# A new order of all steps, new first transfers and no filler products in a two-layer transformer kernel on eight cores

**Profiler page.** One profiled execution on the slowest core, in us unless ns is written; L12 is line 12 of the kernel. 1 busy time (PEld: TensorE's weight loads), 2 busy tenths in 40 slices (PEclk: granted clock), 3 DMA queues, 4 the chain that ended last, 5 costly groups with the idle time before them and its releaser, 6 DMA issues.

```text
span 347.5 us, 6290 instructions; the slowest of 8 cores (337.9 to 347.5 us)
## 1 busy us (share of the span) xinstructions
PE 296.3 (85%) x2108; PEld 231.3 (67%) x2108; DVE 199.2 (57%) x526; ACT 186.2 (54%) x452; POOL 83.8 (24%) x99
## 2 busy tenths in 40 slices
PE   0097999979999997899989979998989998986666
PEld 0097666646667765566769969997866665665556
DVE  2508884747567479535338984436666576415652
ACT  2200596768596778777621422525787787610221
POOL 1010897577575235200002300000000000000000
PEclk9998996989999999999999996659999999998987
DMA  6991110201021102000001060000000001010000
GB/s 152 227 265 61 31 32 15 64 18 30 3 76 51 57 2 62 3 28 20 19 31 62 0 193 20 1 2 30 2 0 18 26 8 32 17 32 0 0 0 17
DMA packets 10927, 14.83 MB, mean 43 GB/s; under 512 B 1936, under 2 KB 7184, under 8 KB 10896
## 3 DMA queue, kind: packets, MB, share of 16 engines
q1 hardware_dynamic: 10032, 12.85, 13.2%
q10 hardware_dynamic: 864, 1.57, 1.9%
HBM read 14.24 MB, written 0.18 MB: 41 GB/s over the span
## 4 chain that ended last, share of the span: by engine, by line
PE 66%; DVE 11%; DMA 7%; issue 6%; ACT 5%; SPq 2%; POOL 1%; DVEq 0%; ACTq 0%
PE pj_bank L989 11%; PE s_pair L956 10%; PE pj_bank L966 10%; PE pj_bank L815 5%; PE pj_bank L823 4%; PE pj_bank L817 4%; PE pj_bank L816 4%; DMA r_sb<-r_s 3%; DMA lnc<-rows 3%; PE pj_bank L1001 3%; ACT probs L1225 2%; PE pj_bank L1058 2%; PE pj_bank L1047 2%; PE pj_bank L882 2%; PE pj_bank L852 2%
## 5 line engine op out<-in xcount | busy, mean ns | idle before, releaser
L1452 DVE TENSOR_REDUCE negmax<-s_pair 128x2 f32<-128x1024 f32 x48 | 58.2, 1218 | 23.5 <-PE s_pair L956 23.3
L1225 ACT ACTIVATE probs<-s_pair,negmax 128x512 f32<-128x512 f32 x96 | 65.5, 690 | 4.8 <-DVE negmax L1452 4.4
L1235 ACT COPY pT<-pj_bank 128x512 f32<-128x512 f32 x88 | 49.3, 588 | 25.1 <-PE pj_bank L966 24.4
L966 PE MATMUL pj_bank<-ident,probs 128*128 128x128 f32 x384 | 54.5, 280 | 2.9 <-DVE oT L1479 0.9
L966 PEld LDWEIGHTS pj_bank<-ident,probs 128*128 128x128 f32 x384 | 42.0, 141 | 18.3 <-issue 14.1
L989 PE MATMUL pj_bank<-pT,v_sb 128*64 128x256 f32 x384 | 47.1, 388 | 0.0
L989 PEld LDWEIGHTS pj_bank<-pT,v_sb 128*64 128x64 f32 x384 | 25.8, 138 | 15.3 <-issue 3.0
L823 PE MATMUL pj_bank<-ident 128*128 128x128 f32 x180 | 26.8, 308 | 5.9 <-DVE rot_k L1443 1.8
L823 PEld LDWEIGHTS pj_bank<-ident 128*128 128x128 f32 x180 | 25.1, 221 | 7.7 <-DVE rot_k L1443 2.3
L1479 DVE TENSOR_TENSOR oT<-pj_bank,r_sb 128x256 f32<-128x256 f32 x24 | 10.2, 424 | 30.3 <-PE pj_bank L989 15.9
L956 PE MATMUL s_pair<-k_hi,q_hi 64*128 64x512 f32 x96 | 24.3, 501 | 1.1 <-ACT probs L1225 0.7
(11 more groups left out here) (188 smaller groups left out, 614.5 us busy)
## 6 DMA issues: line engine op xcount, KB each, us to landing
r_sb<-r_s SPq DMA_DIRECT2D x48, 64.0 KB, 2.6
stage<-w SPq DMA_DIRECT2D x11, 256.0 KB, 3.0
raw<-w ACTq DMA_DIRECT2D x6, 256.0 KB, 9.1
raw<-w SPq DMA_DIRECT2D x3, 384.0 KB, 11.1
wo<-wo SPq DMA_DIRECT2D x2, 512.0 KB, 7.9
rope_cs<-tables SPq DMA_DIRECT2D x1, 544.0 KB, 14.2
f<-f SPq DMA_DIRECT2D x2, 256.0 KB, 7.6
raw<-w SPq DMA_DIRECT2D x1, 512.0 KB, 12.8
```

What stands on the lines that cost most here:

```text
L966: ins = pe.transpose(pj("t", u, head, kk)[:, at_col:at_col + P], probs[:, u % 2, t, head, kt * P:(kt + 1) * P], ident[:, :])
L1225: act.activation(probs[:, u % 2, t, head, :], scores("sm", u, t)[:, head, :], ACT.Exp, bias=negmax[:, u % 2, t, head:head + 1], accum_out= ...
L1235: act.copy(pT[:, u % 2, head, 2 * kk:2 * kk + 2, :], pj("t", u, head, kk).rearrange("p (k q) -> p k q", q=W)).then_inc(S["pt_act"], 1)
L1452: dve.tensor_reduce(negmax[:, u % 2, t, :], scores("sm", u, t)[:, :, :], AX_X, ALU.max, negate=True).then_inc(S["max_made"], 1)
```

**Timings so far.**

- times of three runs: 348.5, 357.4, 357.28 us; median 357.28
- profiled execution: span 347.5 us on its slowest core, beside the lowest listed time of 348.5 us
- spans of the 8 cores: 337.9 to 347.5 us
- TensorE busy: 296.3 us (85%)
- VectorE, ScalarE, GpSimd busy: 199.2, 186.2, 83.8 us
- DMA: 14.83 MB, mean 43 GB/s

**Computes.**

```python
# layer 0
a = ln(x)*(1 + cond@g1_w + g1_b) + (cond@b1_w + b1_b)
x = attn(a, a, rope, sa_wq, sa_wkv) @ sa_wo + sa_bo + x
c = adaln(x, cond, ...same weights...)
x = attn(c, ln(context), rope, ca_wq, ca_wkv) @ ca_wo + ca_bo + x
x = gelu(adaln2(x) @ ff_w1 + ff_b1) @ ff_w2 + ff_b2 + x
# layer 1: scale, shift = split(cond@W + b); no rope; x = normalised(x)*(1+scale)+shift
x = attn(h, h, q1, k1, v1) @ o1_w + o1_b + x
x = attn(h2, context, q2, k2, v2) @ o2_w + o2_b + x
a, gate = split(h3 @ ff_w1 + ff_b1); x = a*gelu(gate) @ ff_w2 + ff_b2 + x
```

**Change tried.** Four things change. No `warm` step is left. Every other step has a new number. The first transfers are issued in a new order, x comes in a layout that needs no rearranging, the condition and the column tables come in one transfer (`small`), the row tables in one tensor. And where a step waits for several semaphores, the waits for a free buffer come first and those for the data last. The arithmetic of each step is the same.

```diff
-WARMS = 45
+WARMS = 0
 STARTS = {
-    "warm": (1, 2, 3, 4, 5, 7, 9, 12, 14, 16, 19, 21, 34, 37, 38, 40, 42, 43, 50, 197, 228, 330, 511, 725, 728,
-        730, 811, 814, 1092, 1094, 1096, 1099, 1101, 1106, 1111, 1113, 1116, 1120, 1122, 1132, 1134, 1136,
-        1139, 1141, 1146),
-    "whi": (6, 27, 30, 33, 36, 41, 79, 93, ...
+    "whi": (20, 13, 15, 26, 40, 29, 52, 90, ...
-    "ada": (24, 264),
+    "ada": (8, 86),
-    "ctxt": (46, 0),
+    "ctxt": (85, 313),
-    "norm": (8, 13, 423, ...
+    "norm": (3, 6, 434, ...
-    "turn": (29, 32, 474, ...
+    "turn": (23, 32, 473, ...
...
         @block.sync
             for c in range(2):
-                sp.dma_start(x_sb[...], x_rows[...]).then_inc(x_loaded[c], 16)
-            sp.dma_start(condT[:, :], cond_in).then_inc(cond_loaded, 16)
-            sp.dma_start(cols[0][:, :], colp[0]).then_inc(cond_loaded, 16)
+                sp.dma_start(x_sb[...], x_in[...]).then_inc(x_loaded[c], 16)
             sp.dma_start(source(1), w128[0][:, chunk_columns(1)]).then_inc(w_in[1], 16)
             sp.dma_start(rope_cs[:, :], tables).then_inc(rope_in, 16)
+            sp.dma_start(source(3), w128[0][:, chunk_columns(3)]).then_inc(w_in[3], 16)
+            sp.dma_start(bias_rows[...], row_in_[0:1, 0:6 * D].broadcast_to([P, 6 * D])).then_inc(rows_in, 16)
             sp.dma_start(ctx_sb[:, :], ctx_in).then_inc(ctx_loaded, 16)
-            sp.dma_start(lnc[...], rowp[0][...]).then_inc(ctx_loaded, 16)
-            sp.dma_start(cols[1][:, :], colp[1]).then_inc(rows_in, 16)
-            for li in range(LAYERS):
-                sp.dma_start(bias_rows[li][...], rowp[li][...]).then_inc(rows_in, 16)
+            sp.dma_start(lnc[...], row_in_[...]).then_inc(ctx_loaded, 16)
             sp.dma_start(raw_cols[...], w128[1][:, columns_of(1, "ada")]).then_inc(ada_in[1], 16)
-            sp.dma_start(wo[:, :, :], wo_in_[0]).then_inc(wo_in, 16)
-            sp.dma_start(f2[:, :, :], f2_in_[0]).then_inc(f2_in, 16)
...
         @block.scalar
-            act.dma_start(source(0), w128[0][:, chunk_columns(0)]).then_inc(w_in[0], 16)
             act.dma_start(raw_cols[...], w128[0][:, columns_of(0, "ada")]).then_inc(ada_in[0], 16)
-            for c in range(2, FIRST):
+            act.dma_start(small_sb[:, :], small_in_).then_inc(small_in, 16)
+            for c in (2, 0, 5, 4):
                 act.dma_start(source(c), w128[0][:, chunk_columns(c)]).then_inc(w_in[c], 16)
...
             def turn_probs(u, head, kk):
+                claim("t", u, head, kk)
                 pe.wait_ge(S["exp_made"], last("exp_made", [("exp", u, t, head) for t in range(GT)]))
-                claim("t", u, head, kk)
```

More of the change, by code:

```diff
@@ L120 @@
 TURNED_DVE = {(u, h, kk) for first, end, parts in TURNED_BY_VECTOR for u in range(first, end) for h, kk in parts}
-WARMS = 45
+WARMS = 0
 STARTS = {
-    "warm": (1, 2, 3, 4, 5, 7, 9, 12, 14, 16, 19, 21, 34, 37, 38, 40, 42, 43, 50, 197, 228, 330, 511, 725, 728,
-        730, 811, 814, 1092, 1094, 1096, 1099, 1101, 1106, 1111, 1113, 1116, 1120, 1122, 1132, 1134, 1136,
-        1139, 1141, 1146),
-    "wld": (66, 80, 94, 109, 154, 171, 293, 309, 357, 374, 471),
-    "whi": (6, 27, 30, 33, 36, 41, 79, 93, 144, 127, 271, 204, 347, 367, 460, 676, 698),
-    "wlo": (10, 31, 73, 69, 52, 58, 83, 97, 148, 130, 288, 215, 350, 371, 466, 680, 706),
-    "ada": (24, 264),
-    "vecs": (35, 270),
-    "cxl": (54, 710),
-    "ctxt": (46, 0),
[L135 to L163, removed]
[4 rows of a table removed]
[L168 to L193, removed]
[3 rows of a table removed]
[L197 to L200, removed]
[15 rows of a table removed]
[L216 to L231, removed]
-    "ctc": (707, 719, 735, 738, 1126, 1128),
-    "cout": (709, 721, 742, 747, 1129, 1130),
-    "gate": (763, 771, 760, 768, 790, 787, 785, 792, 1155, 1152, 1159, 1149),
-    "gelu": (778, 775, 764, 772, 793, 791, 788, 796, 1158, 1154, 1162, 1151),
-    "up": (1157, 1161, 1150, 1153),
-    "hid": (1160, 1163, 1164, 1156),
@@ new lines @@
+    "wld": (1, 7, 74, 97, 168, 116, 300, 180, 335, 371, 518),
+    "whi": (20, 13, 15, 26, 40, 29, 52, 90, 143, 109, 285, 148, 323, 360, 512, 661, 683),
+    "wlo": (24, 17, 19, 31, 45, 36, 69, 92, 162, 113, 296, 175, 333, 365, 515, 702, 690),
+    "ada": (8, 86),
+    "vecs": (14, 96),
+    "cxl": (2, 705),
+    "ctxt": (85, 313),
+    "ctxc": (89, 341),
+    "vt": (98, 725),
+    "vtc": (115, 732),
+    "kt": (134, 746),
+    "vw": (174, 123, 782, 786),
+    "vwc": (225, 149, 787, 791),
+    "ctxn": (54,),
@@ new lines @@
+    "krot": (141,),
+    "ksum": (145,),
+    "kswap": (155,),
+    "diag": (191,),
+    "ktc": (751,),
+    "f2l": (9, 781),
+    "wol": (5, 605),
+    "kw": (772, 758),
+    "kwh": (777, 764),
+    "kwl": (778, 768),
+    "wqt": (743, 734),
+    "wqc": (749, 738),
+    "norm": (3, 6, 434, 607, 712, 727, 760, 784, 1067, 1096),
+    "nrm": (21, 28, 467, 623, 721, 745, 774, 803, 1072, 1101),
+    "turn": (23, 32, 473, 628, 723, 750, 779, 806, 1073, 1102),
+    "shift": (27, 34, 481, 631, 726, 753, 783, 810, 1075, 1104),
@@ new lines @@
+    "high": (30, 37, 487, 634, 728, 754, 785, 814, 1076, 1105),
+    "low": (33, 41, 493, 636, 729, 755, 788, 817, 1077, 1106),
+    "root": (4, 10, 12, 18, 11, 16, 22, 25, 440, 444, 453, 461, 610, 613, 617, 620, 716, 717, 718, 720, 730,
+        733, 737, 740, 761, 762, 765, 771, 789, 792, 794, 798, 1068, 1069, 1070, 1071, 1097, 1098, 1099,
+        1100),
+    "bias": (43, 38, 470, 632, 722, 748, 775, 1074, 1103),
[4 rows of a table added]
+    "hi_k": (67, 104, 135, 172, 208, 237, 269, 302, 804, 866, 816, 898, 796, 812, 801, 848, 842, 830, 896,
+        834, 855, 836, 824, 827),
@@ new lines @@
+    "lo_k": (76, 107, 137, 179, 211, 240, 274, 311, 808, 870, 819, 902, 800, 815, 805, 849, 844, 833, 901,
+        837, 857, 840, 828, 831),
+    "rot_k": (49, 82, 118, 144, 186, 219, 248, 284),
+    "sum_k": (57, 94, 124, 153, 194, 226, 255, 292),
+    "q": (39, 35, 68, 75, 103, 154, 190, 238, 247, 288, 318, 356, 401, 477, 452, 503, 818, 835, 860, 890,
+        919, 940, 969, 998),
+    "hi_q": (58, 51, 100, 146, 165, 205, 242, 276, 306, 344, 383, 391, 433, 499, 476, 523, 822, 839, 865,
+        894, 925, 943, 973, 1002),
@@ new lines @@
+    "lo_q": (66, 71, 102, 152, 184, 218, 246, 287, 316, 345, 384, 394, 437, 502, 480, 526, 825, 843, 867,
+        899, 927, 950, 976, 1005),
+    "recip": (111, 150, 200, 224, 256, 289, 325, 352, 398, 414, 439, 466, 488, 533, 557, 576, 876, 905, 931,
+        959, 981, 1007, 1033, 1043),
+    "r": (119, 173, 202, 227, 262, 305, 337, 361, 400, 416, 443, 474, 490, 542, 561, 578, 882, 906, 944,
+        962, 997, 1010, 1035, 1045),
+    "rc": (121, 176, 215, 232, 263, 308, 339, 367, 405, 426, 446, 478, 495, 544, 563, 580, 884, 909, 946,
+        964, 1000, 1016, 1038, 1048),
@@ new lines @@
+    "rd": (130, 188, 230, 241, 275, 320, 347, 376, 418, 436, 459, 494, 510, 554, 570, 588, 897, 920, 958,
+        970, 1014, 1025, 1044, 1059),
+    "av": (147, 207, 231, 271, 293, 331, 372, 381, 430, 479, 463, 513, 530, 556, 586, 591, 895, 926, 963,
+        978, 1018, 1026, 1062, 1060),
+    "o": (158, 214, 239, 281, 299, 340, 379, 388, 442, 489, 472, 520, 537, 566, 590, 596, 917, 934, 968,
+        985, 1024, 1031, 1064, 1063),
+    "rot_q": (47, 42, 73, 79, 108, 159, 198, 253, 264, 294, 322, 359, 404, 483, 456, 507),
@@ new lines @@
+    "sum_q": (50, 46, 81, 88, 114, 170, 206, 268, 280, 301, 328, 364, 408, 486, 462, 511),
[3 rows of a table added]
+    "max": (87, 99, 122, 133, 151, 166, 192, 203, 229, 244, 259, 272, 291, 304, 326, 343, 373, 382, 368,
+        390, 409, 423, 428, 448, 464, 475, 514, 522, 531, 539, 551, 569, 851, 861, 879, 892, 908, 922, 929,
+        941, 953, 971, 979, 989, 999, 1027, 1019, 1034),
+    "exp": (91, 95, 105, 101, 127, 132, 138, 140, 156, 160, 182, 178, 199, 216, 212, 209, 234, 235, 252,
[15 rows of a table added]
+    "out": (342, 425, 568, 599, 1039, 1065),
@@ new lines @@
+    "half": (350, 574, 1047),
+    "fout": (752, 776, 1122),
+    "res": (432, 708, 757, 604, 724, 780, 1066, 1095, 1124),
+    "cq": (589, 615, 597, 595, 608, 638, 612, 625, 637, 656, 640, 654, 653, 669, 663, 681),
+    "ra": (592, 619, 600, 601, 611, 644, 622, 633, 639, 660, 646, 658, 671, 673, 666, 684),
+    "rbc": (593, 602, 614, 624, 643, 648, 675, 670),
+    "rbp": (594, 606, 616, 627, 645, 649, 678, 674),
+    "rb": (626, 598, 641, 629, 662, 668, 676, 687),
+    "cs": (603, 630, 609, 618, 621, 647, 635, 642, 650, 665, 657, 672, 682, 686, 679, 689, 1078),
@@ new lines @@
+    "cmax": (651, 652, 692, 695, 1079, 1080),
+    "csub": (655, 664, 698, 699, 1081, 1082),
+    "cexp": (659, 667, 700, 703, 1083, 1084),
+    "csum": (680, 677, 704, 706, 1085, 1086),
+    "cnorm": (688, 685, 707, 710, 1087, 1088),
+    "cturn": (691, 693, 709, 713, 1089, 1090),
+    "ctc": (694, 696, 711, 715, 1091, 1093),
+    "cout": (697, 701, 714, 719, 1092, 1094),
+    "gate": (731, 739, 742, 736, 756, 763, 769, 766, 1107, 1112, 1118, 1108),
```

(99 more changed lines are left out.)

75 lines of the change are left out of this document (36 added, 39 removed), and 44 rows, old and new, of the table STARTS.

**Estimate beforehand.** TensorE was taken to bound the kernel almost everywhere except the start, busy 296.3 of 347.5 us. The terms summed as 348.5 - 16.5 + 4 - 5 + 2 = 333, with 332 us forecast and a range of 322 to 343.

**After the run.** The kernel now needs 7.0% less time.

The changed kernel takes 323.64 us, the median of five runs (322.85 to 327.02). The ratio to the kernel before is 0.9296, with a 95% interval of 0.9201 to 0.939, so 7% faster. Against these the gain is 25 us. The profiled execution of the changed kernel took 327.02 us, beside a span of 325.2 us on its slowest core (316.6 to 325.2 us over the cores). It was the longest of the five: its cores lasted 320.4 us on the mean, those of the other four 317.4 to 318.9, so a stage sum of another kernel that lies 2 us lower says nothing yet.

What follows compares the result with a forecast made beforehand.

Steps and rivals of the forecast that it cites:

- The start's mechanism: Start: TensorE's queue waits until 17.7 us, 7.5 us of fillers behind; first projection from 34.1 to near 17 us.
- the second group of fillers and the context's normalisation: Start: moving both from before the first shift was claimed to be worth some 3 us.
- The transfers inside that term: Start: condition weights and x brought first, so the modulation need not wait until 17.7 us; 5 to 7 us more.
- What the start gives back: Between 35 and 60 us: rope work and splits on busy GpSimd catch up with the earlier TensorE; 4 us lost.
- Fillers and waits further on, 5 us: Behind the start: removed fillers, 0.7 us a step where TensorE is full, and reordered waits bring some 5 us.
- The tail, 2 us lost: Tail: without fillers, 11.5 us of products at 0.81 fall towards 1.2 GHz, costing some 2 us.
- The way to slower: Start, middle, tail: clock stays at half without fillers, adding 16, 12 and 7 us; 366 us; slower by over 2%: 0.04.

**Why the prediction was right, and which term of it was too small.**

The prediction was 332 us, 322 to 343; measured were 323.64. The direction was right and the range held the time, but the sum was 8 us short of the gain.

- **The start's mechanism: right.** The prediction said that TensorE's queue was held until 17.7 us by one transposition for layer 1, with fillers behind it, and that the first projection would move from 34.1 to near 17 us. It came at 17.5. Moving that one step alone in the kernel before brought the first projection from 32.3 to 22.8 us on the mean of six cores, and took 9.1 us off the sum of their stages. (It spoke of 48 filler products; they are 48 records of the profile, two for each product, so 24 products in 12 steps. Their 7.5 us are right. That 3 us come from the second group of fillers and the context's normalisation was not tried alone.)
- **The transfers inside that term: probably too large.** The prediction gave 5 to 7 us of the first projection to the early condition weights and x. With only the old sequence of the transfers put back, the first projection was 1.8 us later and the time 323.79 and 326.88 us. With all of the old transfers, in the old order with the step moved and no fillers, the first projection was 4.7 us later than in the changed kernel (22.6 us), and the first score product only 0.6 us.
- **What the start gives back: right in size.** Of 16.5 us, 4 were to be lost again. On the slowest cores the first projection moved by 16.6 us and the first score product by 11.6, so 5 us were lost; on the mean it moved by 9.7. Whether the rope work and the splits took them, as forecast, was not tried.
- **Fillers and waits further on, 5 us: this is the term that failed.** With the old sequence of waits in the changed kernel the time was no longer (321.47 us), so the waits give nothing. The fillers were a source: four filler steps in self-attention of layer 0 held TensorE 2.8 us, and without fillers that stage of the kernel before took 133.7 us instead of 136.9. But what lies there above all is the order of the steps, for which the prediction had no term: self-attention of layer 0 went from 136.9 to 128.3 us and that of layer 1 from 75.6 to 72.1, 12.1 us together. On the slowest cores TensorE's idle time in them fell from 10.3 to 2.3 and from 5.9 to 3.8 us. I took TensorE's 85% over the span as full wherever it was not starting up; in that stage it was busy 93% of the time, and the missing 7% was a gain to be had.
- **The tail, 2 us lost: right.** Cross-attention of layer 1 went from 18.0 to 20.2 us at a clock of 0.67 instead of 0.90 on the slowest cores. With 22 fillers put back it took 18.4.
- **The way to slower: it came only in the tail.** It had the clock at half over the start, the middle and the tail. The mean clock fell from 0.936 to 0.916 on the slowest cores. On the mean of all cores the time at the lower level rose from 35.4 to 47.4 us, and 11.5 of these 12 us lie in cross-attention and feed-forward of layer 1; in the other stages a rise of 3.5 us and a fall of 3.0 nearly even out.

The main cause of the outcome is the new order of the steps, of which the one step at the head of TensorE's queue is the largest single part that is known. With everything else of the change in place and the old order, the kernel took 346.97 and 349.95 us, as before. With the old order mended at its two visible faults (one step moved, no fillers) it took 342.7, a ratio of 0.9873. That kernel has its first score at 34.0 us, nearly as good a start as the changed kernel's 33.4, and still runs 19 us longer, of which the sequences of the transfers and of the waits, put back one at a time, explain 0 to 3. With the new order up to the end of self-attention of layer 0 and the old one behind it, the time was 332.85 to 337.72 us. So the order is worth about 7 us in self-attention of layer 0 (135.6 against 128.3) and about 9 on the mean behind it.

TensorE's idle time in self-attention of layer 0, on the mean of the cores, shows it most plainly. In the old order it was 10.2 us, 10.5 with the one step moved (six cores), 10.0 without fillers, 11.5 with both, and 9.3 with all of the new transfers and waits. In the new order it was 2.0, and between 1.7 and 2.0 with the old waits, with the old transfers, with the old order behind this stage, and with the late fillers put back.

Fillers do not change this. With the step moved and all fillers kept, the old order took 342.08 us; against the new order with its late fillers put back (321.89 us) its stages are 13.9 us longer in sum on the same six cores, and without fillers in either the difference is 15.8.

What stays open: which single moves inside the order remove the idle time. Orders don't divide freely: the new order's start followed by the old order took 357.65 us. Several of these kernels have only one or two executions to compare, and the stages are of one execution each. Open too is how much of the time behind self-attention of layer 0 is the clock, whose stages differ between cores of one execution (47.6 to 55.6 us for cross-attention and feed-forward of layer 0).

The Trainium skill's page "Perfetto Trace Analysis", section "Optimization Strategy", says to take the most contended engine of a stage and find the gaps between its slices. The trace agrees: idle time of 10.3 us in all was in the stage that looked full.

**What to carry to other kernels.**

When each engine runs a fixed list of steps, look first at the head of every list: one step that waits for late data holds all behind it, and work placed as filler then becomes delay. Then take the idle time of the bounding engine stage by stage, not its share of the span, for even a stage in which it was 93% busy left 8 us to a better order. A new order is worth what all of it fits together to: test it whole and against its own transfers, since the old order with the new transfers, and the new start with the old order, both lost the whole gain, while the new order with the old sequence of transfers kept all but 0 to 3 us.
